# A state-space convolution fused with a low-rank-adapted linear layer: the opening's order set anew, first filters by narrow products, filter stores from GpSimd's queue, and the last tile's low-rank products inside its third column group

**Profile.** How to read it: one execution, slowest core, us unless ns; L and a number is a source line. 1 busy time by engine, 2 the same in 40 slices (tenths; PEclk the granted TensorE clock), 3 DMA queues, 4 the chain that set the end, 5 groups by cost and what they waited for, 6 DMA issues and landing times.

```text
span 340.5 us, 8185 instructions
## 1 busy us (share of the span) xinstructions
PE 304.0 (89%) x2872; PEld 232.0 (68%) x2872; DVE 222.4 (65%) x789; ACT 161.9 (48%) x323; POOL 3.7 (1%) x20
## 2 busy tenths in 40 slices
PE   0024998779999999999999999999999999999995
PEld 0013975746868696868777786869686877868663
DVE  6876999988666757576666666675867475543232
ACT  3959997486354444628282644445372422201000
POOL 4000000000000000000000000000000000000000
PEclk9999999999999999999999999999999999999999
DMA  7926929039756757392928375564839273913011
GB/s 258 412 93 231 334 71 340 10 126 318 242 203 184 257 167 277 105 330 77 324 73 278 136 246 194 190 249 151 290 91 347 70 264 120 329 42 125 0 64 62
DMA packets 33282, 65.39 MB, mean 192 GB/s; under 512 B 7402, under 2 KB 9706, under 8 KB 33260
## 3 DMA queue, kind: packets, MB, share of 16 engines
q1 hardware_dynamic: 33260, 65.10, 55.0%
HBM read 55.55 MB, written 8.68 MB: 189 GB/s over the span
## 4 chain that ended last, share of the span: by engine, by line
PE 79%; DVE 10%; DMA 5%; ACT 3%; issue 2%; SPq 0%; DVEq 0%
PE lin L557 49%; PE conv L533 24%; PE lin L577 4%; DMA toep<-kernels 3%; DMA kernels<-k_parts 1%; ACT damp L387 1%; DVE kern L780 1%; DVE x_lo L830 1%; DVE y L652 1%; PE k_sums L507 1%; DVE res L652 1%; DMA rate<-rates 1%; DMA swapped<-wave 1%; ACT w_lo L414 1%; PE z_turned L567 1%
## 5 line engine op out<-in xcount | busy, mean ns | idle before, releaser
L557 PE MATMUL lin<-w_hi,y_hi 128*128 128x364 f16 x384 | 121.8, 317 | 0.1
L557 PE MATMUL lin<-w_hi,y_lo 128*128 128x364 f16 x384 | 121.7, 317 | 0.0
L557 PE MATMUL lin<-w_lo,y_hi 128*128 128x364 f16 x384 | 121.5, 316 | 0.0
L533 PE MATMUL conv<-x_hi,toep 128*128 128x256 f16 (+7 forms) x1024 | 103.2, 228 | 5.4 <-DMA toep<-kernels 4.4
L533 PE MATMUL conv<-x_lo,toep 128*128 128x256 f16 (+7 forms) x512 | 95.8, 227 | 0.0
L533 PEld LDWEIGHTS conv<-x_hi,toep 128*128 128x128 f16 x1024 | 79.9, 98 | 10.1 <-issue 4.3
L426 ACT ACTIVATE y_hi<-y 128x1024 f16<-128x1024 f32 x16 | 16.9, 1057 | 75.8 <-DVE y L652 75.8
L557 PEld LDWEIGHTS lin<-w_hi,y_lo 128*128 128x128 f16 x384 | 37.2, 97 | 22.1
L652 DVE SCALAR_TENSOR_TENSOR y<-conv,y_scale,mask 128x256 f32<-128x256 f32 x64 | 27.8, 479 | 36.7 <-PE conv L533 36.7
L557 PEld LDWEIGHTS lin<-w_hi,y_hi 128*128 128x128 f16 x384 | 37.3, 97 | 20.5 <-issue 0.4
L557 PEld LDWEIGHTS lin<-w_lo,y_hi 128*128 128x128 f16 x384 | 37.4, 97 | 20.1
(11 more groups left out here) (153 smaller groups left out, 269.9 us busy)
## 6 DMA issues: line engine op xcount, KB each, us to landing
toep<-kernels SPq DMA_DIRECT2D x32, 1024.0 KB, 7.9
xc<-x_cols SPq DMA_DIRECT2D x16, 512.0 KB, 3.8
res<-x_rows SPq DMA_DIRECT2D x16, 512.0 KB, 9.7
out<-res SPq DMA_DIRECT2D x15, 512.0 KB, 2.8
w_raw<-weights SPq DMA_DIRECT2D x4, 1092.0 KB, 8.2
kernels<-k_parts SPq DMA_DIRECT2D x64, 4.0 KB, 1.4
swapped<-wave SPq DMA_DIRECT2D x26, 32.0 KB, 2.3
b_raw<-lora_b SPq DMA_DIRECT2D x1, 512.0 KB, 13.8
```

Source lines behind the costliest of these rows:

```text
L533: mm = pe.matmul(conv[h // 2][:, h % 2, d:BLOCKS], toep[:, u, h, part, d * P:(d + 1) * P], x[:, u, h, 0:n], start=(d == 0 and part == 0 an ...
L557: mm = pe.matmul(lin[c][:, 0:CH], first[:, u, k], second[:, k, c * CH:(c + 1) * CH], start=(k == 0 and first is y_hi and second is w_hi), ...
```

**Starting point.**

| what | value |
|---|---|
| median of 3 runs | 343.29 us (342.83 to 343.71) |
| the profiled execution's own time | 342.32 us |
| its span | 340.5 us |
| TensorE (PE) busy | 304.0 us, 89% |
| VectorE (DVE) busy | 222.4 us, 65% |
| ScalarE (ACT) busy | 161.9 us, 48% |
| chain that ended last, by engine | PE 79%, DVE 10%, DMA 5%, ACT 3% |
| granted TensorE clock | 1.00 in every stretch |
| 20 to 31 us: busy of 11 us | PE 2.90, DVE 8.38, ACT 8.96 |
| 40 to 48 us: busy of 8 us | PE 7.62, DVE 7.80, ACT 7.94 |
| 64 to 72 us: busy of 8 us | PE 4.36, DVE 7.41, ACT 4.09 |
| 80 to 100 us: busy of 20 us | PE 20.00, DVE 14.01, ACT 10.50 |
| load of `b_raw`, issued at 7.66 us | 13.8 us to landing |

**Reference program.**

```python
K = 2.0 * jnp.einsum('hn,hnl->hl', Cs, jnp.exp(P)).real     # one filter of 1024 taps per feature, 64 waves
y = causal_convolution(u * mask, K) + u_m * D[:, None]      # written with rfft/irfft in the reference
y = y * mask                                                # mask: position < length of the batch row
out = jnp.einsum('bsd,od->bso', y, W) + b                   # 1024 x 1024
scores = y @ gate_w.T + gate_b                              # picks one of the ranks 8, 16, 32, 64
lora = [y @ A[:r].T @ B[:, :r].T for r in RANKS]            # only the picked one is added
x = x + out + picked_lora                                   # x: 32 batch rows, 64 features, 1024 positions
```

**Modification.** The first two filters' sums are made by four narrow products into 32 columns instead of one 128 by 128 product, so that one VectorE operation scales them and adds the skip weight; later tiles add it in each of the four scalings. The stores of the first filters stay on SyncE's queue with a semaphore of their own, and all others go to GpSimd's. Eight products on constants are put ahead of the first convolution on TensorE. ScalarE's and VectorE's opening is put in another order: the second tile's exponentials behind the first sines, the first filters' split ahead of the second ramp product, the weights' square sum later, the third tile's square sum two weight blocks earlier, the bias split in two. In the last tile the low-rank products of two column groups are issued inside the third group.

```diff
+WARM_UP = 8
 HALF = RMAX
 LAST = 96
+LAST_K = 5
...
+def kern_steps(g):
+
+    return 2 * g if isinstance(g, int) and g < 2 else 5 * g - 6
...
                     sp.wait_ge(conv_done, 2 * t - 2)
                 for p in range(PAIRS):
-                    sp.wait_ge(k_out[p], t * 32 + 32)
+                    if later(t, 1):
+                        sp.wait_ge(k_out[p], (t - 1) * 32 + 32)
+                    else:
+                        sp.wait_ge(k_first[p], 32)
                     src = bass.AP(scratch.tensor, t * (HT * 2 * KROW) + (2 * p * 2 * KROW + 1),
                                   [[1, P], [KROW, 4], [1, LENGTH]])
                     sp.dma_start(toep[:, u, 2 * p:2 * p + 2].rearrange("p h s n -> p (h s) n"), src)\
                         .then_inc(toep_in[u][p], 16)
 
-            def store_kernels(g):
-                at = [g * (2 * HT * KROW) + (j * 2 * KROW + P) for j in range(HT)]
-                if not isinstance(g, int):
-                    at = [sp.snap(a) for a in at]
-                sp.wait_ge(k_split, g + 1)
+            def store_first():
+                sp.wait_ge(k_split, 1)
                 for j in range(HT):
-                    dst = bass.AP(scratch.tensor, at[j], [[STEP, STEP], [KROW, 2], [1, STEP]])
-                    sp.dma_start(dst, k_parts[STEP * j:STEP * (j + 1)]).then_inc(k_out[j // 2], 16)
+                    dst = bass.AP(scratch.tensor, j * 2 * KROW + P, [[STEP, STEP], [KROW, 2], [1, STEP]])
+                    sp.dma_start(dst, k_parts[STEP * j:STEP * (j + 1)]).then_inc(k_first[j // 2], 16)
 
             def swap_waves(g, r):
                 sp.wait_ge(wave_set, g + 1)
...
             for row in (HALF, LAST):
                 sp.dma_start(bias_raw[row:row + 1], bias.partition_broadcast(1)).then_inc(bias_in, 16)
             sp.wait_ge(pad_out, 16)
-            store_kernels(0)
+            store_first()
             load_toep(0, 0)
-            store_kernels(1)
             load_toep(1, 1)
             load_x(2, 0)
             load_x(3, 1)
-            store_kernels(2)
             load_toep(2, 0)
             load_res(0, 0)
             load_res(1, 1)
             swap_waves(3, 1)
-            store_kernels(3)
             store(0, 0)
             swap_waves(4, 0)
 
...
                     load_toep(t + 1, 1 - u)
                 if known(t, TILES):
                     load_res(t, u)
-                if known(t + 2, TILES):
-                    store_kernels(t + 2)
                 store(t - 1, 1 - u)
                 if known(t + 3, TILES):
                     swap_waves(t + 3, 1 - u)
...
             pool.wait_ge(pool_chain, 14)
             pool.engine_nop().then_inc(rows_set, 1)
 
+            def store_kernels(g):
+                at = [g * (2 * HT * KROW) + (j * 2 * KROW + P) for j in range(HT)]
+                if not isinstance(g, int):
+                    at = [pool.snap(a) for a in at]
+                pool.wait_ge(k_split, g + 1)
+                for j in range(HT):
+                    dst = bass.AP(scratch.tensor, at[j], [[STEP, STEP], [KROW, 2], [1, STEP]])
+                    pool.dma_start(dst, k_parts[STEP * j:STEP * (j + 1)]).then_inc(k_out[j // 2], 16)
+
+            for g in range(1, 4):
+                store_kernels(g)
+
+            def step(t, u):
+                if known(t + 2, TILES):
+                    store_kernels(t + 2)
+
+            run_steps(pool, step)
+
 
         @block.scalar
         def _(act):
...
             act.activation(sm["tanh"][:], decay[:, 0], ACT.Tanh, scale=0.5).then_inc(half_set, 1)
             act.wait_ge(consts_set, 1)
             damp_waves(0, 0)
-            damp_waves(1, 1)
             act.wait_ge(turns_set, 1)
             act.activation(sm["sin"][:], turns[:, 0], ACT.Sin, scale=0.5 * TURN).then_inc(half_set, 1)
             act.activation(sm["cos"][:], turns[:, 0], ACT.Sin, bias=quarter_all[:], scale=0.5 * TURN)\
                 .then_inc(half_set, 1)
             turn_waves(0)
+            damp_waves(1, 1)
+            damp_waves(2, 0)
             square_w(0)
+            turn_waves(1)
+            split_x(0, 0)
             square_w(2)
-            turn_waves(1)
             square_w(4)
-            split_x(0, 0)
+            square_x(1, 1)
+            turn_waves(2)
             square_w(6)
-            square_x(1, 1)
-            damp_waves(2, 0)
-            turn_waves(2)
             split_x(1, 1)
             for k in range(4):
                 split_w(k)
...
             act.wait_ge(rows_set, 1)
             split_x(2, 0)
             split_y(1, 1)
+            square_x(3, 1)
             damp_waves(4, 0)
             split_z(0, 0)
             turn_waves(4)
 
             def step(t, u):
-                if known(t + 1, TILES):
-                    square_x(t + 1, 1 - u)
                 if known(t + 3, TILES):
                     damp_waves(t + 3, 1 - u)
                 if known(t, TILES):
...
                 split_z(t - 1, 1 - u)
                 if known(t + 3, TILES):
                     turn_waves(t + 3)
+                if known(t + 2, TILES):
+                    square_x(t + 2, u)
 
             run_steps(act, step, 1)
...
                 if later(g, 1):
                     pe.wait_ge(k_split, g)
                     pe.wait_ge(y_scale_set, 4 * g - 3)
-                pe.matmul(k_sums[:, 0:P], mode[:], wave[:, r, 0], start=True, stop=True).then_inc(k_summed, 1)
+                if isinstance(g, int) and g < 2:
+                    for h in range(HT):
+                        mm = pe.matmul(k_sums[STEP * h:STEP * (h + 1), 0:STEP], mode[:, h], wave[:, r, 0, h],
+                                       start=True, stop=True, tile_position=(0, STEP * h))
+                else:
+                    mm = pe.matmul(k_sums[:, 0:P], mode[:], wave[:, r, 0], start=True, stop=True)
+                mm.then_inc(k_summed, 1)
 
             def sum_squares(t, u):
                 pe.wait_ge(x_square_set, t + 1)
...
                 if (t, h) == (0, 1):
                     sum_reach(1)
                     sum_squares(1, 1)
+                if (t, h) == (0, 2):
+                    swap_waves(2, 0)
+                if (t, h) == (0, 3):
                     sum_weights()
-                if (t, h) == (0, 3):
-                    swap_waves(2, 0)
                 if (t, h) == (1, 1):
                     sum_waves(2, 0)
                 if (t, h) == (2, 2):
...
                     pe.wait_ge(z_lo_set, t)
                 pe.transpose(z_turned[:, 0:P], z_open[:], ident[:]).then_inc(z_turn_done, 1)
 
-            def multiply_z(t):
+            def multiply_z(t, groups=(2, 0, 1)):
                 if isinstance(t, int) and t == 0:
                     pe.wait_ge(b_low_set, 2)
                 pe.wait_ge(z_lo_set, t + 1)
                 pe.wait_ge(z_high_set, t + 1)
-                for c in (2, 0, 1):
+                for c in groups:
                     w = Z0 if c == 2 else CH
                     for z, b in ((z_parts, b_hi), (z_high, b_low)):
                         mm = pe.matmul(lin[c][:, 0:w], z[:], b[:, c * CH:c * CH + w],
...
                         multiply(0, 0, c, k)
                     if k == 3:
                         sum_reach(2)
-                    if k == 5:
                         sum_squares(2, 0)
 
             def linear(t, u, g=None):
...
                     pe.wait_ge(res_set, 3 * t - 2 + n)
                     for k in range(BLOCKS):
                         multiply(t, u, c, k)
+                        if isinstance(t, int) and (t, c, k) == (TILES - 1, 1, LAST_K):
+                            multiply_z(t, (2, 0))
                     if c == 0:
                         if g is not None:
                             sum_waves(g, 1 - u)
                         turn_z(t)
-                multiply_z(t)
+                multiply_z(t, (1,) if isinstance(t, int) and t == TILES - 1 else (2, 0, 1))
 
             def sum_reach(g):
                 pe.wait_ge(k_reach_set, g + 1)
                 pe.matmul(k_reach_sum, ones[:], k_reach[:], start=True, stop=True).then_inc(k_reach_done, 1)
+
+            def warm_up(n):
+                for _ in range(n):
+                    pe.matmul(lin[0][:], ones[:], bc(ones[:], 1, [P, 4, P]), start=True, stop=True)
 
             pe.wait_ge(consts_set, 1)
             sum_squares(0, 0)
...
             sum_reach(0)
             swap_waves(1, 1)
             sum_waves(1, 1)
+            warm_up(WARM_UP)
             convolve(0, 0)
             convolve(1, 1)
             first_linear()
...
                 link(dve.memset(tile[0:WAVES], upper))
                 link(dve.memset(tile[WAVES:P], lower))
             link(dve.memset(quarter_all[:], 0.25 * TURN))
+            link(dve.memset(skip_wide[:], 0.0))
 
 
             dve.wait_ge(rates_in, 16)
...
             def take_kernels(g):
 
                 dve.wait_ge(k_summed, g + 1)
-                for j in range(HT):
-                    rows = slice(STEP * j, STEP * (j + 1))
```

(65 more changed lines are left out.)

**Effect.** The kernel now needs 0.55% less time.

The changed kernel takes 341.19 us (median of 4 runs, 340.83 to 341.46) against 343.14 us before in the same series: 1.95 us less, ratio 0.9945 with a 95% interval of 0.9923 to 0.9967. In a second series it took 340.62 us against 342.99 us, ratio 0.9926 (0.9897 to 0.9954). The profiled execution took 341.32 us, its span 339.3 us.

A forecast was written before the change was run, and what follows sets the result against it. Unbroken matmul work from about 80 us on leaves gains only in the opening, where VectorE becomes the limit, and the last microsecond: 3 + 0.6 + 0.5 = 4.1 us, giving 339.2 us, range 336.4 to 342.0.

The forecast's parts named there:

- The first filters are split 3.2 us earlier, and their matrix comes 1.8 us earlier.: Opening: eight exponentials moved back (about 1.7 us) and shorter filter taking (about 1.5 us); stores queue behind input loads, leaving 1.8 us.
- Products on constants in TensorE's wait are worth 2 us at the first convolution.: Opening, TensorE: warm-up products fill its wait, so convolution pairs take 0.37 us instead of 0.60; estimated 2 us over two feature groups.
- The second tile's matrix comes 3 us sooner.: Opening: with its stores on GpSimd's queue and an earlier split, the second filter's matrix lands about 3 us sooner.
- The weight splits come 2.5 us sooner and about 3 us survive to the third tile's start.: Opening: VectorE becomes the limit, its weight splits come about 2.5 us sooner, and about 3 us survive to the third tile.
- The 0.38 us wait ahead of `x_size`: Opening, VectorE: moving up the second tile's square sum was to spare the wait before x_size at 54.49 us.
- 0.6 us more from the bias split's place and shorter filter taking.: Beyond the lead at the third tile's start: the bias split's new place and shorter filter taking add 0.6 us.
- 0.5 us at the end.: Last microsecond: two of three result updates (1.03 us) run under matmuls, saving 0.5 us.

**Why the prediction was wrong: the direction held, the opening's gain was taken at twice its size.**

339.2 us was forecast, 4.1 us less than before; 1.95 us less were measured, and 2.37 us when the same kernel was timed again.

The main cause of the measured gain is that VectorE's chain in the opening ends 1.7 us earlier (TensorE starts the second tile's linear stage at 68.72 us instead of 70.45), with about 0.5 us at the end. The main cause of the shortfall is the weights' scale, one number by which both engines scale and split all weights. The new order computes it behind the first results of the convolution, so it came at 36.49 us instead of 34.34 us before; ScalarE stood idle for 3.76 us ahead of the weight split, and the split, with all that ScalarE does behind it, delayed the third tile. With the scale put back (and twenty products on constants in one wait of TensorE in both kernels) the span fell from 338.0 to 336.6 us and the median from 340.81 to 338.73 us. With the scale put back alone the median fell only from 340.62 to 339.95 us, and in its profile TensorE's clock fell at another wait. In the few executions with a mean granted clock of 1.000 the span was 336.2 and 336.3 us with the scale put back, 338.0 to 338.7 us without, and 340.2 to 340.7 us before the change. So about 4 us, the forecast sum, are there once the scale is not late and no clock is lost.

- *The first filters are split 3.2 us earlier, and their matrix comes 1.8 us earlier.* Nearly right: the split ended near 18.7 us instead of 21.5 us, 2.9 us earlier, and the first convolution began 2.1 us earlier.
- *Products on constants in TensorE's wait are worth 2 us at the first convolution.* Wrong. The first 24 convolution products took 3.04 us before, with the eight products, and without them; the next 24 took 2.2, 2.40 and 1.76 us; and without them the kernel took 341.04 us, the same. In another execution of the changed kernel the first 48 took 3.2 us, so the pace differs between executions of one program. It does lie on the path here, because the weights' scale stands behind the first results: in that execution the scale came at 34.65 us and the third tile's split at 55.20 us instead of 55.95. But TensorE then waited 3.0 us for the second tile's matrix, so that of 2.2 us at the first convolution 0.75 us were left at the third tile.
- *The second tile's matrix comes 3 us sooner.* Right in the main: 40.2 us against 42.8 us. The second filter was split 3.6 us earlier (at 24.84 instead of 28.48 us), while the way from its stores to the matrix's load was no shorter: GpSimd issued the four stores from 25.16 us on, and SyncE waited for them until 30.10 us (4.94 us; before, from 28.51 to 32.77, 4.26 us). No run puts these stores back on SyncE's queue, so the queue's own part is not shown. The Trainium skill, page "DMA: Bandwidth & Descriptors", section "SWDGE vs HWDGE vs iDMA", has each DMA engine alternate between the two kinds of queue; these stores took about 5 us beside the 2 MB load of the first matrix, and no run here shows the alternation itself.
- *The weight splits come 2.5 us sooner and about 3 us survive to the third tile's start.* This is the step that failed: it took VectorE for the limit and left out that the weight split waits for the scale, which the change moves. VectorE's last weight split ended 1.4 us sooner (52.7 against 54.1 us), but VectorE was not the limit: ScalarE, which began the weights 1.9 us later, reached the third tile's split at 54.77 us instead of 55.31 us, and VectorE waited 0.8 us for it. The third tile's convolution began 0.9 us sooner in this execution, 1.65 us in the one with a fast first convolution, and 2.7 us with the scale put back (55.48 instead of 58.17 us), near the forecast 3. The 0.38 us wait ahead of `x_size`, the third tile's square sum, is gone as forecast.
- *0.6 us more from the bias split's place and shorter filter taking.* Right: the lead grew from 0.9 to 1.7 us by the second linear stage, where the 0.55 us wait for the swapped waves is gone.
- *0.5 us at the end.* Right: from TensorE's last product to the end of the span 3.3 us (335.98 to 339.3) instead of 3.8 (336.65 to 340.5).
- *Not in the sum: TensorE's clock.* In the profile after, 2.5 us of idleness ahead of the linear products were followed by a granted clock of 0.50 from 70 to 73.5 us, and 48 products took 9.16 us. In another execution of the same kernel the same 2.5 us were not followed by a fall, and the transpose behind these products came at 76.36 us instead of 78.12; with 20 products on constants in the wait it came at 76.83 us. This does not set the two kernels apart in the medians, since most executions of the kernel before lose clock too (table below); it makes the two profiled spans, 340.5 and 339.3 us, an unequal pair. It explains a part of the shortfall at most: in the executions with a mean clock of 0.999 or 1.000 the spans were 340.2 to 340.7 us before and 337.6 and 338.2 us after, 2.0 to 3.1 us and not 4.1.

**What to carry to other kernels.**

An early lead is worth what the slowest of the engines behind it passes on: before an opening is set in a new order, follow every one-time product (here a single scale on which eight splits of 1.2 us wait) on each engine, and don't move it behind work that waits. Products put ahead to bring TensorE to pace pay in full only if the next operand is there when the first stage ends. Before two spans are compared, read the granted clock of both, and compare executions with the same clock; judge small differences by many runs.

**What the runs showed of the hardware.**

One program, the kernel before, in 28 executions on two chips:

| mean granted clock | span, us |
|---|---|
| 0.997 to 1.000 | 340.2 to 340.7 |
| 0.992 to 0.995 | 341.0 to 342.1 |
| 0.989, 0.990 | 342.6 to 343.2 |

Most of a spread of 3 us goes with the mean granted clock, and whether the clock falls in a wait differs between executions: the kernel before had 3.1 us of idleness at 67.3 us without a fall in its profile; the changed one had 2.5 us with a fall in one profile and 2.5 us without a fall in another. The Trainium skill, page "TensorE: Matmul & The Clock Gate", Part 1, says: "the default state is throttled, and activity releases the throttle"; the falls behind waits and the two levels agree with it.

The granted clock in the records is not always the pace: from 28 to 32 us of the profile after it stands at 1.00 while a pair of 256-column products took 0.61 us (at 31.09 us), against 0.37 us later (at 35.16 us). The same part of that page of the Trainium skill warns that such events in traces have been seen to be unreliable, and this trace bears it out; the products' own durations decide.
